# A token stage in straight code: groups over six slots, plain float32 products, routing by pairs of groups

### What does this kernel compute?

```python
xn = layernorm(x)
delta = softplus(xn @ W1.T + b1)                 # (8192, 256)
Bm, Cm = xn @ W2.T + b2, xn @ W3.T + b3          # (8192, 16) each
x = x + xn * delta * (Bm * Cm).sum(-1)           # what the einsums amount to
xn = layernorm(x)
probs = softmax(xn @ router)                     # (8192, 8)
weights, experts = top_k(probs, 2); weights = softmax(weights)
out = x + sum_k weights_k * (silu(xn @ gate[e_k]) * (xn @ up[e_k])) @ down[e_k]
```

### Which lines change?

The first stage is written out with no hardware loop. A group passes over six slots: routing handles two groups at a time (the last two groups one by one), so a group's scatters come five or six slots after its z. The z product is two plain float32 products per column, the bias product has 128 rows (all but two of them zero), and the split of the transposed activations goes. The inverse square root of both norms is one power on GpSimd in place of a logarithm and an exponential on ScalarE and four VectorE steps. Six buffers hold rows in place of two. Weights are one tensor of 3072 per part and expert, split in thirds: six experts in the slots, the seventh near the end of the stage, the eighth within stage two. Stage two is also straight code. The routing (pick, put) is the same arithmetic on tiles of 8 x 8 in place of 4 x 8, with fewer steps.

```diff
+XS = 4
+ROWS = 6
+BATCHES = [(g, 2) for g in range(0, GROUPS - 2, 2)] + [(GROUPS - 2, 1), (GROUPS - 1, 1)]
+PICK_AT = [g + n + 2 for g, n in BATCHES]
+PLACE_AT = [t + 1 for t in PICK_AT]
+BATCH_OF = [b for b, (g, n) in enumerate(BATCHES) for _ in range(n)]
+SCATTER_AT = [PLACE_AT[BATCH_OF[g]] + 1 + g - BATCHES[BATCH_OF[g]][0] for g in range(GROUPS)]
+SLOTS = PLACE_AT[-1] + 2
+EARLY = E - 2
...
-    xt_hi = place("xt_hi", [P, G, DC, P], f32r)
-    xt_lo = place("xt_lo", [P, G, DC, P], f32r)
-    wz = place("wz", [P, 2, DC, NZ], f32r)
-    ones_row = place("ones_row", [2, P], f32r)
+    xt = place("xt", [P, 2, G, DC, P], f32)
+    wz = place("wz", [P, DC, NZ], f32)
+    ones_r = place("ones_r", [P, P], f32r)
+    rows = place("rows", [P, ROWS * G, ROW], f32)
...
+        def pieces_in(t):
+            first = 3 * (t - 2) // 2
+            return [p for p in (early_piece(n) for n in range(first, 3 * (t - 1) // 2)) if p]
...
     @block.gpsimd
...
+                def scatter(g, first, last):
+                    b = BATCH_OF[g]
+                    eng.wait_ge(placed, b + 1)
+                    eng.wait_ge(ids_in, g + 1)
+                    for n in range(first, last):
+                        k, c = n // G, n % G
+                        to = (g - BATCHES[b][0]) * G + c
+                        eng.indirect_dma_start(
+                            sorted_rows, bass.IndirectOffsetOnAxis(pos[:, b % 4, k, to:to + 1], 0),
+                            rows[:, g % ROWS * G + c, :], None).then_inc(scattered[g % ROWS], 16)
+                def inverse_roots(t):
+                    first, last = (0 if t + 1 < GROUPS else G), (2 * G if t >= 1 else G)
+                    eng.wait_ge(ln_in, t + 2)
+                    eng.tensor_tensor(rstd[:, t % 2, first:last], spread[:, first:last], root[:, first:last],
+                                      ALU.pow).then_inc(root_out, 1)
+                def slot(t):
+                    ready = [g for g in range(GROUPS) if SCATTER_AT[g] == t]
+                    for g in ready:
+                        scatter(g, 0, TOP_K * G // 2)
+                    if t <= GROUPS:
+                        inverse_roots(t)
+                    for g in ready:
+                        scatter(g, TOP_K * G // 2, TOP_K * G)
+                    g = group(t - 1)
+                    if g is not None:
+                        if g >= ROWS:
+                            eng.wait_ge(scattered[g % ROWS], scatters_of(g - ROWS))
+                        eng.iota(rows[:, g % ROWS * G:g % ROWS * G + G, ID].bitcast(i32), pattern=[[1, G]], base=g * G,
+                                 channel_multiplier=COLS).then_inc(ids_in, 1)
+                    g = group(t)
+                    if g is not None:
+                        for half in range(2):
+                            cols = slice(2 * half, 2 * half + 2)
+                            eng.wait_ge(y_done, 2 * g + half + 1)
+                            eng.tensor_tensor(x[:, g % XS, cols], x[:, g % XS, cols], sp[:, cols], ALU.add)\
+                                .then_inc(x2_done, 1)
...
     @block.scalar
...
+                def slot(t):
+                    first, second, third = group(t), group(t - 1), group(t - 2)
+                    if third is not None:
+                        copy_xt2(third, 0)
+                    for e, i in pieces_in(t):
+                        eng.wait_ge(w_loaded[e], 16)
+                        A.activation(high_piece(e, i), raw_piece(e, i), ACT.Copy).then_inc(w_hi, 1)
+                    if third is not None:
+                        copy_xt2(third, 1)
+                    for b in range(len(BATCHES)):
+                        if PICK_AT[b] == t:
+                            n = BATCHES[b][1] * G
+                            eng.wait_ge(shifted, b + 1)
+                            A.activation(wide[:, 1, 0:n], wide[:, 0, 0:n], ACT.Exp).then_inc(exps, 1)
+                    if first is not None:
+                        exponential(first, 0)
+                    if second is not None:
+                        norm_x2(t, 0)
+                    if first is not None:
+                        own.mark(exponential(first, 1))
+                        need(eng, y_done, 2 * first)
+                        A.activation(cc[:], z_view[:, :, D + N:NZ], ACT.Copy).then_inc(c_copied, 1)
+                    if second is not None:
+                        norm_x2(t, 1)
+                    if first is not None:
+                        own.wait()
+                        A.activation(sp[:], sp[:], ACT.Ln, bias=1.0).then_inc(soft, 1)
+                    for b in range(len(BATCHES)):
+                        if PICK_AT[b] == t:
+                            n = BATCHES[b][1] * G
+                            eng.wait_ge(gap, b + 1)
+                            A.activation(g8[:, 5, 0:n], g8[:, 4, 0:n], ACT.Exp).then_inc(gap_exp, 1)
+                    if t + 1 < GROUPS:
+                        norm_x(t)
+                        copy_xt(t + 1)
+                    if t == GROUPS + 1:
+                        eng.wait_ge(w_loaded[EARLY], 16)
+                        for i in range(PIECES):
+                            A.activation(high_piece(EARLY, i), raw_piece(EARLY, i), ACT.Copy).then_inc(w_hi, 1)
...
     @block.vector
...
+                def slot(t):
+                    lead, first, second = group(t + 1), group(t), group(t - 1)
+                    p = t % 2
+                    picks = [pick(b) for b in range(len(BATCHES)) if PICK_AT[b] == t]
+                    puts = [put(b) for b in range(len(BATCHES)) if PLACE_AT[b] == t]
+                    for weigh, weights_out, positions in puts:
+                        weigh()
+                    if lead is not None:
+                        stats_x(lead, 0)
+                        stats_x(lead, 1)
+                    for weigh, weights_out, positions in puts:
+                        weights_out()
+                    if lead is not None:
+                        stats_x(lead, 2)
+                        measured = mark(stats_x(lead, 3))
+                    for weigh, weights_out, positions in puts:
+                        positions()
+                    for shift_logits, *_ in picks:
+                        shift_logits()
+                    if second is not None:
+                        for c in range(G):
+                            last = stats_x2(second, c)
+                        measured = mark(last)
+                    if lead is not None or second is not None:
+                        low, top = (0 if lead is not None else G), (2 * G if second is not None else G)
+                        own.wait(measured)
+                        for c in range(low, top):
+                            last = V.bn_aggr(mv[:, p, c], stats[:, c])
+                        mark(last)
+                        own.wait()
+                        V.tensor_scalar(spread[:, low:top], mv[:, p, low:top, 1], EPS, None, ALU.add).then_inc(ln_in, 1)
+                    for _, first_best, first_taken, _, _ in picks:
+                        first_best()
+                        first_taken()
+                    pieces = pieces_in(t)
+                    for e, i in pieces[0:1]:
+                        eng.wait_ge(w_hi, PIECES * e + i + 1)
+                        V.tensor_tensor(low_piece(e, i), raw_piece(e, i), high_piece(e, i).bitcast(f32), ALU.subtract)\
+                            .then_inc(w_lo, 1)
+                    if lead is not None or second is not None:
+                        eng.wait_ge(root_out, t + 2)
+                        V.scalar_tensor_tensor(shift[:, p, low:top], mv[:, p, low:top, 0], -1.0, rstd[:, p, low:top],
+                                               ALU.mult, ALU.mult).then_inc(shifts, 1)
+                    for _, _, _, second_best, second_taken in picks:
+                        second_best()
+                        second_taken()
+                    for e, i in pieces[1:]:
+                        eng.wait_ge(w_hi, PIECES * e + i + 1)
+                        V.tensor_tensor(low_piece(e, i), raw_piece(e, i), high_piece(e, i).bitcast(f32), ALU.subtract)\
+                            .then_inc(w_lo, 1)
+                    if t == -1:
+                        set_bias()
+                    if first is not None:
+                        g = first
+                        eng.wait_ge(c_copied, g + 1)
+                        summed = mark(V.tensor_tensor(bc[:], z_view[:, :, D:D + N], cc[:], ALU.mult))
+                        own.wait(summed)
+                        summed = mark(V.tensor_reduce(s_bc[:], bc[:], X, ALU.add))
+                        eng.wait_ge(soft, g + 1)
+                        V.scalar_tensor_tensor(sp[:], sp[:], LN_TOP, z_view[:, :, 0:D], ALU.min, ALU.max)\
+                            .then_inc(z_free, 1)
+                        own.wait(summed)
+                        eng.wait_ge(z_free, g + 1)
+                        for c in range(G):
```

(176 more changed lines are left out.)

899 lines of the change are left out of this document (327 added, 572 removed).

### What did one profiled run look like?

The page is one execution under the profiler, slowest core; times in us unless marked ns, Lnnn a source line. Parts: engine busy times, 40 slices in busy tenths (PEclk is TensorE's granted clock), DMA queues, the critical chain, the costliest instruction groups (busy, mean ns, idle before and its releaser), DMA issues.

```text
span 1058.4 us, 22064 instructions
## 1 busy us (share of the span) xinstructions
PE 933.6 (88%) x5142; PEld 788.0 (74%) x5143; DVE 481.8 (46%) x1498; ACT 443.4 (42%) x929; POOL 408.2 (39%) x446
## 2 busy tenths in 40 slices
PE   4788778688941999999999999999999999999995
PEld 3677667567730888888888888888888888887884
DVE  3777778778745333333333333333333333333331
ACT  4465746556433333333333333333333333333332
POOL 0156555645654233333333333333333333333333
PEclk9655655665555999999999999999999999999997
DMA  3244444543245133333333333333333333333332
GB/s 101 90 166 168 164 141 141 184 146 131 102 144 175 34 54 51 52 53 50 50 50 50 50 52 54 50 52 53 50 50 50 50 51 55 51 47 53 50 56 26
DMA packets 55461, 84.79 MB, mean 80 GB/s; under 512 B 7681, under 2 KB 43522, under 8 KB 55170
## 3 DMA queue, kind: packets, MB, share of 16 engines
q0 software_dynamic: 25584, 35.08, 19.6%
q1 hardware_dynamic: 29842, 49.35, 15.4%
HBM read 39.59 MB, written 44.80 MB: 80 GB/s over the span
## 4 chain that ended last, share of the span: by engine, by line
PE 60%; DMA 4%; issue 3%; ACT 0%; POOL 0%; SPq 0%; ACTq 0%; DVE 0%; POOLq 0%
PE z L1025 14%; PE z L1027 11%; PE z L1026 11%; PE bank L1043 6%; PE bank L1042 6%; PE bank L1044 6%; PE bank L1033 5%; DMA out<-y,idw 3%; PE bank L1009 3%; DMA xg<-sorted_rows 1%; ACT y L968 0%; SPq L910 0%; POOL out L930 0%; ACT ht L960 0%; ACTq L963 0%
## 5 line engine op out<-in xcount | busy, mean ns | idle before, releaser
L930 POOL DMA_INDIRECT out<-y,idw x135 | 210.2, 1557 | 147.7 <-ACT y L968 118.4
L1025 PE MATMUL z<-gate_up_hi,xg_t 128*128 x540 | 225.7, 418 | 15.2 <-issue 10.6
L991 DVE TENSOR_TENSOR h<-h,z 128x512 f32<-128x512 f32 x135 | 92.8, 687 | 314.5 <-ACT h L956 309.4
L1027 PE MATMUL z<-gate_up_hi,xg_t 128*128 x540 | 212.8, 394 | 0.0
L1026 PE MATMUL z<-gate_up_lo,xg_t 128*128 x540 | 211.7, 392 | 0.0
L956 ACT ACTIVATE h<-z 128x512 f32<-128x512 f32 x135 | 80.7, 598 | 288.9 <-PE bank L1033 286.0
L1042 PE MATMUL bank<-down_hi,ht 128*128 x540 | 163.9, 304 | 1.8 <-DVE ht L994 1.6
L363 POOL DMA_INDIRECT sorted_rows<-rows,pos x128 | 129.2, 1009 | 93.7 <-DVE pos L702 59.6
L920 POOL COPY idw<-xg 128x9 int32<-128x9 int32 x135 | 25.8, 191 | 336.6 <-DMA out<-y,idw 325.7
L1043 PE MATMUL bank<-down_lo,ht 128*128 x540 | 153.0, 283 | 0.0
L1044 PE MATMUL bank<-down_hi,ht 128*128 x540 | 152.9, 283 | 0.0
(11 more groups left out here) (136 smaller groups left out, 1294.0 us busy)
## 6 DMA issues: line engine op xcount, KB each, us to landing
xg<-sorted_rows SPq DMA_DIRECT2D x135, 132.5 KB, 2.1
x<-x_in SPq DMA_DIRECT2D x16, 512.0 KB, 4.1
out<-x SPq DMA_DIRECT2D x16, 512.0 KB, 2.7
gate_up_raw<-gate_up_in SPq DMA_DIRECT2D x12, 512.0 KB, 5.0
down_raw<-down_in SPq DMA_DIRECT2D x12, 256.0 KB, 5.6
out<-y,idw POOLq DMA_INDIRECT x135, 3.8
sorted_rows<-rows,pos POOLq DMA_INDIRECT x128
gate_up_raw<-gate_up_in SPq DMA_DIRECT2D x2, 1024.0 KB, 6.0
```

The costliest lines, as they stand in the source:

```text
L930: eng.indirect_dma_start(out, bass.IndirectOffsetOnAxis(idw[:, (u - 2) % 4, 0:1].bitcast(u32), 0), y[:, u % 2], None, compute_op=ALU.add). ...
L991: V.tensor_tensor(h[:], h[:], gates[u % 2][1], ALU.mult).then_inc(h_done, 1)
L1025: T.matmul(bank, xg_t[:, u % 2, 0, c], hi[:, w], start=c == 0, stop=False)
L1027: last = T.matmul(bank, xg_t[:, u % 2, 1, c], hi[:, w], start=False, stop=c == DC - 1)
```

### How fast was the old version?

| what | value |
|---|---|
| median of 2 runs | 1062.49 us (1061.08 to 1063.9) |
| profiled execution, its time / span | 1060.42 us / 1058.4 us |
| TensorE busy (matmul) | 933.6 us, 88% |
| VectorE / ScalarE / GpSimd busy | 481.8 / 443.4 / 408.2 us |
| mean granted TensorE clock | 0.868 |
| first stage-two load on the chain of waits | from 337.87 us, landed 1.97 us later |
| chain of waits, share of TensorE | 60% |

### Faster or slower?

Change in run time: -4.0%.

The changed kernel takes 1020.06 us (2 runs, 1020.01 to 1020.1) against 1062.49 us, a ratio of 0.9601 with a 95% interval of 0.9546 to 0.9655.

The account below looks back on a forecast made before the run. It took GpSimd's floor to bound first-stage slots: 15 us start, 229 us slots, 61 us drain, 3 us tables make 308 us, 29 us less; with 2 us from stage two, 1062 - 31 = 1031 us, between 1006 and 1062 us.

Parts of the forecast that it names:

- This step of the forecast: Stage two: 721 us in loops at full clock, to which straight code gives perhaps 2 us.
- the slot: First stage: 16 slots of about 14.3 us (229 us), down from 18.8 us, near GpSimd's floor.
- a floor of 13.7 us: First stage, GpSimd per slot: eight scatters 10.2 us, add 2.4 us, power and row numbers an estimated 1 us.
- The drain: End of first stage: six groups, 48 scatters, left behind the last z slot, 61 us against about 20 us before.
- the clock mixed: First stage: TensorE's granted clock, about 0.57 in the old kernel, was expected to stay mixed.
- The other side: First stage: slot stays tied to low clock at 17.5 us; stage 359 us, kernel 1083 us; slower by over 2%: 0.12.

Follow-up runs that it names:

- after_apart_wait: The changed kernel with a semaphore step put back behind each of GpSimd's two waits of a tile in stage two, no loop: 1048.18 us.
- before_straight2: The old kernel with stage two written out straight on every engine, the separate waits kept: 1061.44 us, ratio 0.9999.

### Why was the prediction right in its total and wrong in its parts?

The kernel went from 1062.49 to 1020.06 us, 42 us less, where 31 us less were forecast (1031 us, 1006 to 1062 us). That the total is inside the range is luck: the first stage won 21 us less than forecast and stage two 30 us more, and the two errors largely cancel.

**The main cause: GpSimd's wait in stage two.** Of the 40.2 us between the two profiled spans, 32.3 us came from the 135 tiles of stage two, where the forecast put 2 us. This step of the forecast failed: it held that loops against straight code hardly matter on a TensorE at full clock, and gave the waits that straight code changes no price. The part about loops was right: with stage two straight on every engine of the old kernel and all else kept, it took 1061.44 us, ratio 0.9999. What counts is how GpSimd waits. The old kernel's GpSimd waits in an instruction of its own, with a semaphore step, ahead of the copy of a tile's row numbers and ahead of the DMA that adds the tile to the output: 208 such instructions for the 104 tiles from 420 to 960 us. The changed kernel has no step, and of the two only the wait for the row load, 109 for 109 tiles, is an instruction. Over these tiles the adding DMA began 0.80 us (median) after its operand was ready in the old kernel and 0.28 us after in the changed one, and the copy began 0.25 us and 0.05 us after the landing of the DMA that it waits for. With GpSimd alone in straight code and its waits without the step, the other four engines still looping, the old kernel took 1027.08 us; with the separate waits put into the changed kernel, with no loop, that took 1048.18 us. The two waits were not tried one by one. No run has a loop on GpSimd with its waits without the step, so it is open whether a loop could have kept the short start.

**How GpSimd's waits cost TensorE 0.24 us a tile.** The tiles go round a ring: down product, ScalarE's scaling, the adding DMA (3.7 to 5.0 us from its start to GpSimd's next copy, median 4.04 us before and 3.88 us after), GpSimd's copy, which frees the buffer, the next row load, and TensorE's transposes. The transposes hardly ever waited for the load (0.8 us at one tile of 104 before, 0.9 us in three waits over 109 tiles after); what came late is the gate product behind them. Ahead of it TensorE reads the expert's number from SBUF, and the trace of the old kernel has that read in TensorE's queue, for 420 to 960 us (shortest, median and longest in ns):

```profile
L1016 PEldq TENSOR_LOAD <-tables x104: 297/314/616, 423.3 to 958.4; - x104
```

In all 104 tiles of the old kernel from 420 to 960 us the read started 0.24 to 0.30 us after the landing of the row load that the transposes wait for, and the gate product started no earlier than 0.54 us after the read's end. So the gate product could not start until 1.09 us after the landing at the earliest (0.24 + 0.30 + 0.55 us). Where the load has landed long enough before the transposes this is hidden behind other products, and the gate product starts 0.14 us after the transposes; else it shows as a hole. The median load landed 0.73 us before the transposes in the old kernel and 1.08 us in the changed one, where the read could start 0.04 us after the landing and the gate product 0.89 us after it; the mean from the transposes to the gate product fell from 0.47 to 0.20 us, about the 0.24 us a tile. The ring spans two tiles, and its three steps that shrank (0.52 us, 0.20 us, and 0.10 us from the copy's end to the row load) add up to 0.82 us, against two tiles of 0.24 us and a load issued 0.36 us earlier before its transposes (median 2.82 us before, 3.18 us after).

The separate tensors of the weights and the lighter first stage had no measurable part in it: the old kernel, with both as they were, reaches 4.9 us a tile with GpSimd's straight code and waits without the step. What the forecast missed in the rows was that a TensorE busy to 98% (528.4 of 540 us, with the ends of products modelled) still had its weight loads waiting 32.5 us before the gate product, at 94 tiles of 104.

**The first stage gained 7.9 us, not 29 us, and the slot was the term that failed.** The forecast took 14.3 us for a slot, near a floor of 13.7 us from eight scatters and an add on GpSimd and an estimate of 1 us for the power and the row numbers. Measured were 15.8 us over all slots, and 15.3 to 17.1 us in those with scatters. From 100 to 250 us, in nine slots, GpSimd spent per slot 10.8 us on scatters and their issue where the forecast had 10.2 us, 2.7 us on the adds (2.4 us), 0.9 us waiting for VectorE ahead of the adds (nothing), and 2.3 us on the power and the row numbers (1 us): the power alone took 2.13 us in the mean. It is also in the loop: in one slot VectorE had the variances ready at 166.13 us, GpSimd, still at its scatters, began the power at 168.59 us and ended it at 171.27 us, and the norms of ScalarE started at 171.50 us. With the root on ScalarE instead, the slot fell to 14.2 us and the kernel to 996.55 us, 23.5 us less than the changed kernel. That this is about the forecast's slot is chance, since the forecast had the power on GpSimd. These lines of that slot are from the timeline of the changed kernel:

```profile
165.96 0.17 DVE L590 TENSOR_SCALAR spread<-mv 128x8 f32<-128x8 f32 x1
...
168.59 2.68 POOL L319 TENSOR_TENSOR rstd<-spread,root 128x8 f32<-128x8 f32 x1
...
171.30 0.17 DVE L601 SCALAR_TENSOR_TENSOR shift<-mv,rstd 128x8 f32<-128x8 f32 x1 [1.57 <-POOL rstd L319]
...
171.50 0.60 ACT L393 ACTIVATE rows<-x,shift,rstd 128x256 f32<-128x256 f32 x1 [3.93 <-DVE shift L601]
```

**The drain was nearly right.** The forecast had 61 us for 48 scatters left behind the last slot and 3 us more. Measured: from 261.9 us, 63 us to the end of the last scatter at 325.0 us, and 5 us to the first load. From the last group's softplus to stage two it was 29.7 us more than before, which took nearly all that shorter slots had won (32 us).

**TensorE's z cost less than before and was not the limit.** The forecast left the clock mixed. It rose: the mean granted in 150 to 200 us went from 0.57 to 0.73; why was not tested. In one slot a column took 1.89 us from bias to bias at a granted clock of 0.5, where the old kernel took 2.27 us, and 0.97 us at 1.0. That won little: in 100 to 250 us TensorE was busy 95.7 of 150 us and waited 38.6 us for normed rows. What plain float32 and the pairs in routing are each worth was not measured apart.

**The other side did not come.** The strongest case against put the slot at 17.5 us, tied to the low clock; it was 15.8 us, tied to GpSimd in the slots with scatters.

### What carries over to other kernels?

When code leaves a loop, look at the waits and not only at the branches: a wait that is an instruction of its own with a semaphore step, on an engine that starts DMAs, can be the costly part (here 0.80 us in place of 0.28 us before GpSimd's DMA), and one experiment that keeps the straight code and the separate wait tells the two apart. An engine busy to 98% that still waits before the first product of most tiles isn't at its limit; follow the ring that feeds it around to the step that can be shortened, and look in the engine's queue for small reads that start only once a load has landed (TensorE's here, 0.24 to 0.30 us after the landing). Before a small operation is moved to GpSimd, add it to the queue that it joins, and see what stands ahead of it there.

### What did the runs show of the hardware that wasn't expected?

GpSimd's 128x8 power took 1.65 to 1.68 us in the five slots where no VectorE subtraction of two 1024-wide operands ran at its start, and 2.19 to 2.68 us in the nine where one did. (The powers of 1.01 to 1.04 us are those of 128x4.) A scatter showed the same: 0.97 us at 151.04 us, and 2.06 us at 154.54 us beside such a subtraction. From GpSimd's timeline of the changed kernel, a power without a subtraction, then a scatter without one and a power and a scatter beside one each; after them the two subtractions, from VectorE's timeline:

```profile
103.17 1.67 POOL L319 TENSOR_TENSOR rstd<-spread,root 128x8 f32<-128x8 f32 x1
...
151.04 0.97 POOL L312 DMA_INDIRECT sorted_rows<-rows,pos  x1 [0.30 <-issue]
152.03 2.31 POOL L319 TENSOR_TENSOR rstd<-spread,root 128x8 f32<-128x8 f32 x1
154.54 2.06 POOL L312 DMA_INDIRECT sorted_rows<-rows,pos  x1 [0.20 <-issue]
```

```profile
151.60 1.22 DVE L597 TENSOR_TENSOR w<-raw,w 128x1024 fp32r<-128x1024 f32 x1
...
154.47 1.22 DVE L608 TENSOR_TENSOR w<-raw,w 128x1024 fp32r<-128x1024 f32 x1
```

In all nine slots the power ended 1.50 to 1.54 us after the subtraction's end, though it had begun 0.07 to 0.56 us after the subtraction did, so in this trace GpSimd's operation seems to wait for the one that VectorE has begun. Beside a subtraction the scatter took 1.1 us longer, and the powers 0.5 to 1.0 us. What the two engines share was not tested.

A wait as an instruction of its own, with a semaphore step, cost 0.5 us on GpSimd before a DMA (0.80 us against 0.28 us), and it counts in no busy row: with the steps put back (after_apart_wait) GpSimd has 480 busy instructions, as without them, and 452.6 us busy against 451.6 us. Before the copy the old kernel lost 0.2 us (0.25 us against 0.05 us from the landing of the adding DMA). In straight code with the step it was 0.18 us (before_straight2 and after_apart_wait), so about 0.07 us of the loss goes with the loop, where GpSimd's queue has register instructions at the same line (L259, 104 of 37 to 60 ns and 78 of 32 ns).
